# Another order for the end of attention, row addresses read between loads, and idle transposes on TensorE

## What was changed

Four things. The last sequences' steps, the router of the last tiles and the shared expert's first matmuls stand in another order on TensorE, with the lists of VectorE, ScalarE and GpSimd and the bank numbers rewritten to fit (the list of banks is left out below). VectorE computes `ve` of the last three pieces, where GpSimd did. SyncE reads the row addresses of two blocks ahead of the loads, and the others between loads; it was six ahead. At four places TensorE transposes the identity into a bank that nobody reads: 3 times ahead of each turn of q but the first, 13 times in the first sequence, 22 times ahead of the experts and 40 times behind them. VectorE's multiplications `shared_mul(0)` and `shared_mul(1)` both stand behind the table's last step now, and `tables` on TensorE behind the last of the shared matmuls.

SyncE:

```diff
-            first = [rows_at(b) for b in range(IN_SLOTS)]
+            first = {b: rows_at(b) for b in range(2)}
             sp.wait_ge(sorted_written, 16 * TT * TOP)
             for b in range(IN_SLOTS):
-                load_rows(b, first[b])
+                load_rows(b, first[b] if b < 2 else rows_at(b))
```

TensorE:

```diff
+            def keep_busy(where, n):
+                for k in range(n):
+                    tr(where[:, 0:P], ident[:, :], ident[:, :])
             for i in range(PR):
+                acquire(pe, ("qT", i))
+                if i > 0:
+                    keep_busy(ps(("qT", i)), 3)
                 pe.wait_ge(qrot_ready, i + 1)
-                acquire(pe, ("qT", i))
...
+            for s in range(B):
+                scores_of(s)
+                if s == 0:
+                    acquire(pe, ("T", 0))
+                    keep_busy(ps(("T", 0)), 13)
...
+                if s >= T_LAG:
+                    turned_probs(s - T_LAG)
                 for i in due("y", s):
                     projected(i)
-                for i in due("scored", s):
-                    scored(i)
+                if s < B - 1:
+                    for i in due("scored", s):
+                        scored(i)
+            values(B - 2)
+            scored(3)
+            turned_probs(B - 1)
+            spread_inverse(6)
+            values(B - 1)
+            ranked(3)
+            turned(4)
+            spread_inverse(7)
+            scored(4)
+            projected(5)
+            projected(6)
 
...
-            spread_inverse(7)
-            projected(6)
             shared_up(0, ("g",))
+            ranked(4)
+            shared_up(0, ("u",))
             turned(5)
-            ranked(4)
+            shared_up(1, ("g",))
             scored(5)
-            shared_up(0, ("u",))
             turned(6)
+            shared_up(1, ("u",))
+            scored(6)
             ranked(5)
-            scored(6)
-            shared_up(1, ("g",))
+            shared_up(2, ("g",))
             ranked(6)
-            shared_up(1, ("u",))
             tile_counts()
-            shared_up(2), shared_up(3, ("g",))
+            shared_up(2, ("u",)), shared_up(3)
             tables()
-            shared_up(3, ("u",))
             for i in range(PR):
                 shared_down(i)
...
+            keep_busy(bank[7], 22)
             w = {0: find_weights(0)}
             transposed_in(0), transposed_in(1)
             gate_up(0, w[0])
...
+            keep_busy(bank[2], 40)
             for t in range(TT):
                 pe.wait_ge(ld_y[t], 16)
```

VectorE:

```diff
+                if i >= VE_BY_DVE:
+                    sl = tiles_of_piece(i)
+                    dve.wait_ge(mv_ready, TT + end_of_piece(i))
+                    v.tensor_scalar(ve[:, 0, sl], mv[:, sl, 1], LN_EPS, None, ALU.add)
+                    v.tensor_scalar(ve[:, 1, sl], mv[:, sl, 1], 1 + RMS_EPS, RMS_EPS * LN_EPS, ALU.mult, ALU.add).then_inc(ve_ready, 1)
...
+                    sum_weights(i), place_rows(i)
+                if s < B - 1:
+                    for i in due("scored", s):
+                        route(i)
+            route(3)
+            divided(6)
+            norm_h(4)
+            inverse(7)
+            sum_weights(3), place_rows(3)
             divided(7)
+            route(4)
+            add_y(5)
+            sum_weights(4), place_rows(4)
             add_y(6)
             norm_h(5)
-            place_rows(4), sum_weights(4)
             norm_h(6)
             route(5)
-            place_rows(5), sum_weights(5)
+            sum_weights(5), place_rows(5)
             route(6)
-            place_rows(6), sum_weights(6)
+            sum_weights(6), place_rows(6)
...
-
-            shared_mul(0)
             link(v.tensor_scalar(own_count[:, :], own_count[:, :], float(-HT), 0.0, ALU.add, ALU.max))
...
-            shared_mul(1)
+            shared_mul(0), shared_mul(1)
```

ScalarE (`probs_out` copies out the turned probabilities, as the loop did):

```diff
                 if n >= 2:
                     act.wait_ge(*READ[("u", n - 2)])
                 drained(a.activation(silu_s[n % 2], ps(("g", n))[:, :], ACT.Silu), ("g", n), "A")
+            logits_out(3)
+            probs_out(B - 1)
+            weigh(3)
+            o_out(7)
+            ranks_out(3)
+            h_out(4)
+            copies(4)
+            logits_out(4)
+            x2(3)
+            weigh(4)
+            copies(5)
+            ranks_out(4)
+            x2(4)
+            h_out(5)
             copies(6)
-            h_out(5)
-            ranks_out(4), logits_out(5)
-            x2(4)
+            logits_out(5)
+            h_out(6)
+            copies(7)
             weigh(5)
-            h_out(6)
-            ranks_out(5), logits_out(6)
-            copies(7)
+            logits_out(6)
+            ranks_out(5)
             weigh(6)
             ranks_out(6)
             for n in range(4):
```

GpSimd:

```diff
             def gains(i):
                 sl, n = tiles_of_piece(i), len(PIECES[i])
-                pool.wait_ge(mv_ready, TT + end_of_piece(i))
-                g.tensor_scalar(ve[:, 0, sl], mv[:, sl, 1], LN_EPS, None, ALU.add)
-                link(g.tensor_scalar(ve[:, 1, sl], mv[:, sl, 1], 1 + RMS_EPS, RMS_EPS * LN_EPS, ALU.mult, ALU.add))
+                if i >= VE_BY_DVE:
+                    pool.wait_ge(ve_ready, i - VE_BY_DVE + 1)
+                else:
+                    pool.wait_ge(mv_ready, TT + end_of_piece(i))
+                    g.tensor_scalar(ve[:, 0, sl], mv[:, sl, 1], LN_EPS, None, ALU.add)
+                    link(g.tensor_scalar(ve[:, 1, sl], mv[:, sl, 1], 1 + RMS_EPS, RMS_EPS * LN_EPS, ALU.mult, ALU.add))
                 g.tensor_tensor(scales[:, :, sl], ve[:, :, sl], neghalf[:, 0:2 * n].rearrange("p (k t) -> p k t", k=2), ALU.pow)\
...
             send_rows(1, 2, 4), send_rows(2, 0, 3)
             factors(4)
-            send_rows(2, 3, 4), send_rows(3, 0, 4)
-            factors(5), factors(6)
+            send_rows(2, 3, 4), send_rows(3, 0, 2)
+            factors(5)
+            send_rows(3, 2, 3)
+            factors(6)
+            send_rows(3, 3, 4)
             for i in (4, 5, 6):
                 send_rows(i, 0, 4)
 
```

More of the change, by code:

```diff
@@ L254, in decoder_layer @@
         late_sum_ready = sem("late_sum_ready")
+        ve_ready = sem("ve_ready")
         sum_ready, sum_read, y_used, final_stats = sem("sum_ready"), sem("sum_read"), sem("y_used"), sem("final_stats")
@@ L298, in decoder_layer @@
         T_LAG, PV_LAG = 1, 2
+        VE_BY_DVE = 4
         STEPS = B + PV_LAG
@@ L309, in decoder_layer @@
         idle_sum = lambda s: 6 + (s - 4) // 2 % 2
-        for s in range(STEPS):
-            if s < B:
-                group(("S", s), "V", 0, RT)
+        for s in range(B):
+            group(("S", s), "V", 0, RT)
             if s > PV_LAG and s % 2 == 1:
@@ L320, in decoder_layer @@
                 group(("hT", i), "A", idle_sum(s))
-            if 0 <= s - T_LAG < B:
+            if s >= T_LAG:
                 for u in range(KC * (s - T_LAG), KC * (s - T_LAG) + KC):
@@ L325, in decoder_layer @@
                 group(("y", i), "V", idle_sum(s))
-            for i in due("scored", s):
[L327 to L332, removed]
+            if s < B - 1:
+                for i in due("scored", s):
+                    group(("r", i), "A", idle_sum(s))
+        group(("r", 3), "A", 1)
+        for u in range(KC * (B - 1), KC * B):
+            group(("T", u), "A", 4 + u % 2)
@@ L333, in decoder_layer @@
+        group(("inv", 6), "V", 6)
+        group(("O", 7), "A", 0)
+        group(("rank", 3), "A", 5)
+        group(("hT", 4), "A", 3)
+        group(("inv", 7), "V", 2)
+        group(("r", 4), "A", 4)
+        group(("y", 5), "V", 7)
+        group(("y", 6), "V", 6)
+        group(("g", 0), None, 0)
         group(("rank", 4), "A", 5)
+        group(("u", 0), None, 1)
+        group(("hT", 5), "A", 3)
+        group(("g", 1), None, 2)
         group(("r", 5), "A", 4)
-        group(("u", 0), None, 1)
@@ L336, in decoder_layer @@
-        group(("hT", 6), "A", 6)
+        group(("hT", 6), "A", 3)
+        group(("u", 1), None, 7)
+        group(("r", 6), "A", 4)
         group(("rank", 5), "A", 5)
-        group(("r", 6), "A", 4)
-        group(("g", 1), "A", 2)
+        group(("g", 2), None, 6)
         group(("rank", 6), "A", 5)
-        group(("u", 1), None, 3)
         group(("total", 0), None, 4)
-        group(("g", 2), "A", 0)
         group(("u", 2), None, 1)
-        group(("g", 3), "A", 2)
+        group(("g", 3), None, 0)
@@ L346, in decoder_layer @@
+        group(("u", 3), None, 3)
         group(("tables", 0), None, 5)
-        group(("u", 3), None, 3)
-        group(("sd", 0), None, 6)
+        group(("sd", 0), None, 2)
         group(("sd", 1), None, 7)
-        group(("sd", 2), None, 4)
-        group(("sd", 3), None, 0)
-        DRAINS["V"] += [("y", 6), ("total", 0), ("u", 0), ("u", 1), ("tables", 0), ("u", 2), ("u", 3)]
+        group(("sd", 2), None, 6)
+        group(("sd", 3), None, 4)
```

(72 more changed lines are left out.)

## The computation

```python
x = layernorm(x + linear_attention(x))      # cumsum(k * v) * q, then Wo
x = layernorm(x + cross_attention(x, ctx))  # 32 heads of 8, axial rope, softmax over 64 keys, Wout + bout
x = layernorm(x + ffn(x))                   # the block below
# ffn
h = rmsnorm(x); logits = h @ router_w.T               # 32 experts
w, ids = top_k(softmax(logits), 4); w = w / sum(w)
xs = rows of h sorted by expert                       # 4096 rows
y  = (silu(xs @ w1_gate) * (xs @ w1_up)) @ w2         # ragged, by expert
out = x + sum_k(w * y) + (silu(h @ sg) * (h @ su)) @ sd
```

## The kernel as it stood

| what | before |
|---|---|
| median of 3 runs | 302.54 us (301.14 to 305.76) |
| the profiled execution's own time | 302.26 us, span 300.5 us |
| busy share | PE 84%, DVE 61%, POOL 44%, ACT 41% |
| chain that ended last | PE 59%, DVE 23%, issue 6%, DMA 4% |
| score maximum and subtraction, L993 and L997 | 16 of each, 1216 and 1224 ns |
| scatter of sorted rows, L1376 | 32 issues, 989 ns each |

### Its profile

One profiled execution on the slowest core, in us unless ns is written; L12 is line 12 of the kernel. 1 busy time (PEld: TensorE's weight loads), 2 busy tenths in 40 slices (PEclk: granted clock), 3 DMA queues, 4 the chain that ended last, 5 costly groups with the idle time before them and its releaser, 6 DMA issues.

```text
span 300.5 us, 7217 instructions
## 1 busy us (share of the span) xinstructions
PE 252.7 (84%) x2702; PEld 175.7 (58%) x2702; DVE 182.5 (61%) x475; ACT 123.4 (41%) x271; POOL 130.9 (44%) x194
## 2 busy tenths in 40 slices
PE   4799998958999898998787979999999999960940
PEld 4655477837788787776543655666666556530520
DVE  1599458656687889994557422544444777750790
ACT  2412259674655665875243222333333333300041
POOL 8900003571000217777567300555555555552690
PEclk9999999995899999999799998999999999995795
DMA  7999996600000002259512143354444443104941
GB/s 220 336 342 348 350 212 113 205 1 2 2 4 2 2 4 73 91 151 308 159 55 89 70 114 100 110 158 132 132 123 134 134 131 108 45 2 135 349 163 53
DMA packets 37410, 39.54 MB, mean 132 GB/s; under 512 B 5076, under 2 KB 35200, under 8 KB 37377
## 3 DMA queue, kind: packets, MB, share of 16 engines
q1 hardware_dynamic: 33536, 30.66, 35.9%
q0 software_dynamic: 3840, 8.43, 8.0%
HBM read 27.49 MB, written 13.68 MB: 137 GB/s over the span
## 4 chain that ended last, share of the span: by engine, by line
PE 59%; DVE 23%; issue 6%; DMA 4%; ACT 2%; SPq 2%; POOL 1%; DVEq 0%; POOLq 0%
PE psum L770 14%; PE psum L788 6%; PE psum L700 4%; PE psum L523 4%; DVE negmax L993 4%; PE psum L752 4%; DVE region_w L997 3%; PE psum L668 3%; PE psum L571 2%; PE psum L597 2%; PE psum L686 2%; PE psum L720 2%; DMA region_q<-in_ctx_dram 2%; PE psum L650 2%; PE psum L780 2%
## 5 line engine op out<-in xcount | busy, mean ns | idle before, releaser
L1406 POOL DMA_INDIRECT routed_rows<-region_w,dest x48 | 47.9, 998 | 56.0 <-DVE region_w L1095 48.6
L770 PE MATMUL psum<-big,region_o 128*64 x192 | 48.2, 396 | 0.4 <-ACT region_o L1271 0.4
L1376 POOL DMA_INDIRECT sorted_rows<-region_v,row_i x32 | 31.7, 989 | 10.1 <-issue 7.2
L770 PEld LDWEIGHTS psum<-big,region_o 128*64 128x64 f32 x192 | 25.0, 140 | 15.6 <-issue 5.6
L1271 ACT ACTIVATE region_o<-psum,nw 128x256 f32<-128x256 f32 x48 | 20.0, 470 | 33.4 <-PE psum L752 33.4
L1083 DVE TENSOR_TENSOR region_w<-psum,region_w 128x256 f32<-128x256 f32 x24 | 10.2, 424 | 38.7 <-ACT region_w L1276 38.7
L772 PE MATMUL psum<-big,region_o 128*64 128x256 f32 x128 | 32.7, 401 | 0.0
L1140 ACT ACTIVATE region_w<-psum 128x512 f32<-128x512 f32 x35 | 19.4, 599 | 17.7 <-PE psum L686 14.8
L788 PE MATMUL psum<-big,region_o 128*64 x96 | 24.9, 382 | 1.3 <-DVE region_o L1086 1.2
L993 DVE TENSOR_REDUCE negmax<-psum 128x16 f32<-128x1024 f32 x16 | 19.5, 1216 | 10.4 <-PE psum L668 10.4
L1172 ACT ACTIVATE res<-res,shift,scales 128x256 f32<-128x256 f32 x24 | 13.7, 593 | 24.6 <-DVE shift L921 24.5
(11 more groups left out here) (206 smaller groups left out, 592.4 us busy)
## 6 DMA issues: line engine op xcount, KB each, us to landing
big<-in_L_ffn_w_dram SPq DMA_DIRECT2D x3, 2560.0 KB, 20.1
region_q<-sorted_rows SPq DMA_DIRECT2D x64, 64.5 KB
big<-routed_rows SPq DMA_DIRECT2D x8, 512.0 KB, 7.7
big<-in_L_ffn_w_dram SPq DMA_DIRECT2D x3, 768.0 KB, 8.1
sorted_rows<-fill SPq DMA_DIRECT2D x1, 2064.0 KB, 26.4
region_q<-sorted_rows SPq DMA_DIRECT2D x16, 129.0 KB
big<-in_L_ffn_w_dram SPq DMA_DIRECT2D x3, 512.0 KB, 5.4
res<-in_x_dram SPq DMA_DIRECT2D x2, 512.0 KB, 4.7
```

Source lines behind the costliest of these rows:

```text
L770: mm(gu[0:HT, n * GU:(n + 1) * GU], xT_b[:, c, n * P:n * P + HT], big[:, c * GU:][:, bass.ds(at[n], GU)], start=(c == 0), stop=(c == KC - ...
L1376: g.indirect_dma_start(sorted_rows[:, :], bass.IndirectOffsetOnAxis(ap=row_i[:, t, k:k + 1], axis=0), send[:, t, k, :], None).then_inc(sor ...
L1406: g.indirect_dma_start(routed_rows[:, :], bass.IndirectOffsetOnAxis(ap=dest[:, slot, n:n + 1], axis=0), y_e[slot][:, n, :], None, bounds_c ...
```

## Expected

TensorE was taken to bound the kernel from the end of attention on, with short waits. The sum was 302.5 - 2.6 (first sequences) - 1.8 (end of attention) - 0.2 (experts' start) - 0.6 (end) = 297.3 us, range 293.5 to 301.2.

## Measured

Run time went up by 1.2%.

The changed kernel took 303.48 us (median of 19 executions, 300.98 to 305.09), the kernel before 302.43 us beside it (19 executions, 297.53 to 305.76). The ratio is 1.012, 95% interval 1.0089 to 1.0152: slower, by about 1%. The ratio leaves out executions far above the fastest of their kernel, and the kernel before has more short ones, so it is larger than the quotient of the medians, 1.0035. The forecast was 297.3 us, range 293.5 to 301.2.

A forecast was written before the change was run, and what follows sets the result against it.

The forecast's parts named there:

- I take 2.6 us off: First sequences, clock 0.50 for 10 us: idle transposes hold the clock, half of the matmuls' loss on the path goes, 2.6 us.
- Some 4.5 us: End of attention: last projection starts near 142.5 instead of 146.00 and at full clock; with the matmul behind it, 4.5 us.
- So 1.8 us of the 4.5 remain: Third shared "up" matmul: its wait for VectorE's table grows from 1.66 to 5 to 6 us, leaving 1.8 us gain.
- may: Wait behind VectorE's table: the clock may fall in it, named as a possibility only.
- 0.2 us off: Start of experts: 22 transposes take about 2.4 us, partly hidden, and give back about 1.6 us of half clock.
- 0.6 us off: End of kernel, clock 0.50 from 277 to 281 us: 40 transposes end some 6 us before the data, gaining 0.6 us.
- SyncE's earlier loads of the sorted rows bring little: Start of experts: TensorE starts behind its own shared work, not the row loads from 172.41, so earlier loads bring little.
- The way to the other side: Strongest counter-case, about 303.5 us: table wait loses 2 us of clock, end transposes delay 2 us, VectorE bounds first sequences.

## Afterwards

### Why the prediction was wrong

The prediction was 297.3 us; the kernel took 303.48 us, and 304.02 us when measured again beside 301.22 us of the kernel before.

**The main cause is the stretch from the counts of the experts to the experts' first rows.** It grew from 18.91 to 25.17 us. Up to the counts the new order and the early transposes win: from the first score maximum to the counts it is 88.75 us, against 93.62 us in one trace of the kernel before and 92.34 us in another. Behind the counts more is given back, 6.3 us. TensorE waits there for the bank of the third "up" matmul, which VectorE frees only behind its table: 5.74 us in one trace and 6.05 us in the second, against 1.66 us. In that wait the clock goes to half, and the two groups of matmuls behind it take 3.78 and 2.86 us instead of 1.88 us each. Ahead of the rows stand the 22 idle transposes. Filled with idle transposes of its own, the wait cost no clock: the groups took 1.98 and 1.88 us, the stretch 22.44 us, and the kernel 300.62 us. With the table's order of the kernel before the stretch was 22.63 us and the kernel took 301.6 us, but 2.23 us of the wait had only moved ahead of the counts. Both medians are below the changed kernel's two, which were measured apart; as the kernel before, built twice, gave 300.25 and 303.0 us on one chip, the traces carry this more than the medians do. Nor do the medians single out this stretch: with the wait and its fall of the clock left in, the kernel took 300.66 us when the load of expert weights came later, and 300.86 us without any idle transposes.

The 6.3 us are made up of three parts. The order alone costs 1.9 us: in the kernel with the filled wait TensorE's last shared matmul ends 19.14 us behind the counts (175.94 - 0.87 - 155.93), in the kernel before 17.23 us. The fall of the clock in the wait costs 2.7 us more, and the 22 transposes 1.65 us.

Set against the forecast, the two traces show 0.4 us off (spans of 300.5 and 300.1 us) where 5.2 us were expected. Up to the counts 2.0 us of the gain are missing, 1.58 us of them TensorE's new stop. From the counts to the last shared matmul 1.9 us more are lost than expected, and 0.9 us are missing at the start of the experts and behind it. The medians lie further apart, 303.48 against 297.3 us, and the traces do not place the rest.

Point by point:

- *"I take 2.6 us off" for the early transposes.* The mechanism was right and the size near: the first to the fourth maximum took 10.00 instead of 12.29 us, 2.3 us less. That it would reach the end was wrong. The transposes alone in the kernel before gave 303.13 us beside 302.25 us, and no execution below 302.06 us where the kernel before reached 298.40 us. TensorE had a new stop of 1.65 us in them, and of 1.17 to 1.58 us in the two traces of the changed kernel, in the middle of work that waits for nothing. It was gone with the load of expert weights put off to the counts (DMA share 0.19 instead of 1.06 over the same 4 us; the kernel took 300.66 us), and it was gone without the early transposes. So in these traces it needs both, the busy DMA engines and that place in the program. That it is TensorE's code arriving late fits both, but no run shows it: an instruction packet is among the DMA traffic of 134 to 138 us in the changed kernel, and also in the kernel without any idle transposes, which has the same DMA share of 1.06 there and no stop. The Trainium skill, Runtime: NRT & Kernel Launch, Instruction fetch mechanics, says that a sequencer fetches its code in blocks over a DMA queue of its own, and that the cost of this is mostly hidden; if the stop is code, it was not hidden here.
- *"Some 4.5 us" for the end of attention, by the new order ahead of the shared matmuls.* The first shared gate group came at 141.52 instead of 147.84 us, 6.3 us earlier, and 2.3 us of that are the early part's. So 4.0 us are left to the new order, with the stop of 1.58 us already paid: near the forecast. Some 1.2 us of the lead are gone by the counts, which come 5.1 us earlier.
- *"So 1.8 us of the 4.5 remain", behind the wait for VectorE's table.* This step failed. The wait was foreseen at 5 to 6 us, and it was 5.74 us; what follows from it was priced at 2.7 us. From the counts to TensorE's last shared matmul the changed kernel takes 21.9 us (176.81 - 0.87 - 154.07) and the kernel before 17.2 us (178.11 - 1.68 - 159.20), so it costs 4.6 us. The order itself was priced too high, at 2.7 us where it costs 1.9 us. What failed is the clock: its fall in the wait was left to a "may" and put into the sum at nothing, and it cost 2.7 us. The two groups took 1.90 and 0.98 us more than at full clock.
- *"0.2 us off" for the start of the experts, by 22 transposes that save a half clock there.* About nothing where the clock would have fallen, and a loss where it would not. The rows come 3.30 us behind the last shared matmul with the 22 transposes and 1.65 us without. In return the second block follows 3.49 us behind the first, which took 5.16 us in one trace of the kernel before but 3.52 us in its other, and 3.52 us in the new order without any transposes. With the wait and the later transposes in place, but not these 22, it took 5.03 us. The transposes cost 1.65 us each time, and bring 1.5 to 1.7 us only when the clock would have fallen.
- *"0.6 us off" at the end, by 40 transposes behind the experts.* No gain is seen: from 277 to 281 us the clock is 0.50 with the 40 transposes too, and TensorE is idle for 4.74 us behind them, where 6 us were expected.
- *SyncE's earlier loads of the sorted rows bring little.* Right: they start at 171.42 instead of 172.41 us, and the experts do not start earlier for it.
- *The way to the other side: 303.5 us, by the clock lost behind the table, transposes in the way of real work at both ends, and first sequences that VectorE bounds.* Its time is what was measured, in part by luck. The lost clock happened, with 2.7 us for the 2 us it was given. The transposes were in the way ahead of the experts (1.65 us) and not at the end, and VectorE did not keep the first sequences from getting faster. TensorE's stop was in neither account.

Behind several steps stands one mistake: half clocks were read from a single trace and taken as lasting. In a second trace of the kernel before, the same projection took 1.10 us instead of 2.05 us and the start of the experts had no half clock. A gain that removes them is a gain in some executions only, while the transposes are paid in all.

What stays open: how much of the medians is the stop, how much the fall of the clock behind it, and what makes the stop. VectorE's computing of `ve`, SyncE's address reads between loads and the 40 transposes at the end were never taken out or put in alone. In three of the five traces with the new order and the stop, the pair of projections behind it took 3.34 to 3.47 us instead of 1.97 us; in the three traces of the new order without the stop it never did.

### What to carry to other kernels

Idle work that holds the clock belongs, by these runs, only where the engine waits in any case and for longer than that work lasts; where it stands ahead of real work it is paid in every execution, and the fall that it prevents comes only in some. When work is moved ahead of a wait, look at what the engine will then wait for: here a bank that another engine frees at the end of a serial chain. Take at least two traces of the kernel before you price a fall of the clock.

### What was not expected of the hardware

- TensorE stopped for 1.17 to 1.65 us between two matmuls of one group, with no wait in its program, in all six traces (of five kernels) that had the early transposes and kept the load of weights at the last scores, and in none of the other five traces.
- The falls of the clock move: one kernel showed the half clock at the last projection and at the start of the experts in one execution (mean clock 0.941), and at neither in another (0.945, with a clock of 0.97 over its first 66 us where the first had 1.00). The wait of 5.7 to 6.1 us behind the counts lost the clock in all six traces that had it unfilled.
- One kernel, built twice and run on one chip, gave medians of 300.25 and 303.0 us.
